# Two 16-head attentions: mask by matmul, two-bank reads, kept queries and a new order of steps

### Which function is being tuned?

```python
def _L0_attn_ref(x, Wq, Wk, Wv, Wo, bo):            # x: 2 x 1024 x 128, 16 heads of 8
    ...
    scores = jnp.einsum('bhqd,bhkd->bhqk', q, k)
    causal = jnp.tril(jnp.ones((n, n), dtype=bool))
    scores = jnp.where(causal, scores, -jnp.inf)
    attn = jax.nn.softmax(scores / np.sqrt(HD).astype(np.float32), axis=-1)
    ctx = jnp.einsum('bhqk,bhkd->bhqd', attn, v)
    ...
# in _L0_ffn_ref: 16 heads of 4, without a mask, over the same 1024 tokens of each batch
    scores = jnp.einsum('bhsk,bhtk->bhst', Q[..., :KPH], K) / math.sqrt(KPH)
    attn = jax.nn.softmax(scores, axis=-1)
    ao = jnp.einsum('bhst,bhtv->bhsv', attn, V)
...
x = _layernorm(x + _L0_attn_ref(...))
x = _layernorm(x + _L0_ffn_ref(...))
x = _layernorm(x + _L1_attn_ref(...))               # 16 heads of 64, another phase of the kernel
x = _layernorm(x + _L1_ffn_ref(...))
```

### Which lines change?

- The maxima and the small work use two pairs of banks in place of four single ones, and one reduction reads up to two banks. The mask of a diagonal block is added by a bf16 matmul of an identity and the mask into the same PSUM tile, after each head's score matmul; the mask-and-reduce instruction is gone.
- Queries are projected into their padded form once for each group of heads and kept; "top" computes only the maxima's rows, and VectorE adds them to the queries kept. Before, both were projected for each job and copied by ScalarE.
- One Exp covers up to two banks (`SHARES`: two heads, then one and one, where a head fills a bank; all four heads otherwise).
- The product with the reciprocals moves from GpSimd, which read a copy made by ScalarE, to VectorE, which reads PSUM.
- Two key chunks are weighed one right after the other; the ring of exponentials has four buffers in place of three.
- The order comes from a running count of VectorE's and ScalarE's own time.

```diff
+SHARES = {1: ((0, 2), (2, 1), (3, 1)), 2: ((0, 4),), 4: ((0, 4),)}
...
-        self.tiles = [(c, j, n) for c in self.chunks for n in (BANK // self.width(c),)
-                      for j in range(0, HG, n)]
-
-        self.maxima = [(c, x, j, n) for x in self.halves for c in range(qw // P)
-                       for n in (BANK // self.keys(c, x),) for j in range(0, HG, n)]
+        self.units = [(c, j, heads) for c in self.chunks for j, heads in SHARES[BANK // self.width(c)]]
+
+        self.maxima = [(c, x, j, heads) for x in self.halves for c in range(qw // P)
+                       for heads in (min(HG, 2 * (BANK // self.keys(c, x))),) for j in range(0, HG, heads)]
...
+    timed, ready, made = [], [], {}
+    vector, after = 0.0, {}
     for n, job in enumerate(jobs):
-        count = len(job.maxima)
-        timed += [(n - 1 + MAX_FROM + (MAX_TO - MAX_FROM) * (i + 0.5) / count, ("max", n, i)) for i in range(count)]
-        timed.append((n - 1 + TOP_AT, ("top", n, 0)))
-        for x in job.halves:
-            if (job.g, x) not in made:
-                made.add((job.g, x))
-                timed.append((n - 2 + KEYS_AT + 0.1 * x, ("keys", job.g, x)))
-        timed.append((n - 2 + KEYS_AT + 0.25, ("queries", n, 0)))
-
-
-        if n <= last - late:
-            timed += [(n + 2 + RECIPROCAL_AT, ("reciprocal", n, 0)), (n + INVERSE_AT, ("inverse", n, 0))]
+        if n >= 2:
+            vector = max(vector, ready[n - 2])
+        if job.g not in made:
+            made[job.g] = True
+            timed += [(vector - KEYS_AHEAD + 0.2 * x, ("keys", job.g, x)) for x in range(NB)]
+            timed.append((vector - KEYS_AHEAD + 0.1, ("queries", job.g, 0)))
+        before = vector - 1.0
+        for i, (c, x, j, heads) in enumerate(job.maxima):
+            timed.append((before, ("max", n, i)))
+            before, vector = vector, vector + heads * job.keys(c, x) * VECTOR_NS + VECTOR_FIXED
+        timed.append((vector + 0.4, ("top", n, 0)))
+        ready.append(vector + 2.0)
+    def weigh(at, n, c):
+        timed.append((at, ("weigh", n, c)))
+        if c < jobs[n].chunks[-1]:
+            return
+        timed.append((at + 1.3, ("out", n, 0)))
+        if n < len(jobs) - late:
+            timed.extend([(at + 7.0, ("reciprocal", n, 0)), (at + 13.0, ("inverse", n, 0))])
         else:
-            timed += [(n + at, (kind, n, 0)) for kind, at in (("sums", 1.6), ("spread", 1.7), ("pack", 1.8))]
+            timed.extend([(at + 2.2, ("sums", n, 0)), (at + 3.2, ("spread", n, 0)), (at + 4.4, ("pack", n, 0))])
+
+    scalar, lagging = 0.0, []
+    for n, job in enumerate(jobs):
+        if ready[n] > scalar + 2.0:
+            for chunk in lagging:
+                weigh(scalar + 1.5, *chunk)
+            lagging = []
+        scalar = max(scalar, ready[n])
+        before = scalar - 0.5
+        for i, (c, j, heads) in enumerate(job.units):
+            timed.append((before, ("score", n, i)))
+            if not j:
+                lagging.append((n, c))
+                if len(lagging) > LAG + 1:
+                    weigh(before, *lagging.pop(0))
+                    weigh(before, *lagging.pop(0))
+            before, scalar = scalar, scalar + heads * job.width(c) * SCALAR_NS + SCALAR_FIXED
+    for chunk in lagging:
+        weigh(scalar + 1.5, *chunk)
     return [s for _, s in sorted(timed, key=lambda x: x[0])]
-MAX_FROM, MAX_TO, TOP_AT, KEYS_AT, RECIPROCAL_AT, INVERSE_AT = -0.3, 0.7, 0.8, 0.0, 0.1, 2.6
 LAG = 2
+VECTOR_NS, VECTOR_FIXED, SCALAR_NS, SCALAR_FIXED, KEYS_AHEAD = 1.04e-3, 0.15, 0.83e-3, 0.17, 10.0
 WORK_STEPS = ("max", "top", "keys", "queries", "inverse", "sums", "spread", "pack")
-WORK, TILES = 4, 3
-RING, OUTPUTS = 3, 4
+WORK, TILES = 2, 3
+RING, OUTPUTS = 4, 3
...
-    banks = Banks(ph, [K.bank(i) for i in range(WORK)])
-    tiles = [K.bank(WORK + i) for i in range(TILES)]
-    o_ps = K.bank(WORK + TILES)
+    banks = Banks(ph, [K.psum[:, 2 * i:2 * i + 2, :] for i in range(WORK)])
+    o_ps = K.bank(7)
...
+    unit_banks, used = [], {b: -1 for b in range(TILES)}
+    for n, i in unit_no:
+        c, j, heads = jobs[n].units[i]
+        at, width = len(unit_banks), -(-heads // (BANK // jobs[n].width(c)))
+        first = min(range(TILES + 1 - width), key=lambda b: (max(used[x] for x in range(b, b + width)), b))
+        unit_banks.append((first, width, max(used[x] for x in range(first, first + width))))
+        used.update({x: at for x in range(first, first + width)})
...
+                if kind == "top":
+                    job, w = jobs[n], banks.filled(dve, work[s])
+                    own = qp[:, job.g, job.q0:job.q0 + job.qw]
+                    dve.tensor_tensor(own, w[:, 0, 0:job.qw], own.bitcast(F32), ALU.add).then_inc(banks.free[work[s][0]], 1)
+                if kind == "queries":
+                    w = banks.filled(dve, work[s])
+                    nq = max(job.q0 + job.qw for job in jobs)
+                    if nq > BANK:
+                        src, dst = w, qp[:, n, :].rearrange("p (x k) -> p x k", x=NB)
+                    else:
+                        src, dst = w[:, 0, 0:nq], qp[:, n, 0:nq]
+                    dve.tensor_copy(dst, src).then_inc(banks.free[work[s][0]], 1)
+                if kind == "inverse":
+                    w, qw = banks.filled(dve, work[s]), jobs[n].qw
+                    if n >= 2:
+                        dve.wait_ge(s_ctc[n % 2], 16 * HG * (n // 2))
+                    dve.tensor_tensor(ct[n % 2][:, 0:qw], oe[n % OUTPUTS][:, 0:qw], w[:, 0, 0:qw], ALU.mult)\
+                       .then_inc(banks.free[work[s][0]], 1)
...
-                    if job.diagonal(c, x):
-
-                        for h in range(heads):
-                            last_read = dve.tensor_tensor_reduce(
-                                w[:, keys * h:keys * h + keys], w[:, keys * h:keys * h + keys], K.maskq[:, BANK - keys:], -1.0, BIG,
-                                ALU.add, ALU.min, dst[:, h:h + 1])
+                    used = -(-heads // (BANK // keys))
+                    if heads // used == 1:
+                        src = w[:, 0:used, 0:keys]
+                    elif used == 1:
+                        src = w[:, 0, 0:heads * keys].rearrange("p (j k) -> p j k", k=keys)
                     else:
-                        last_read = dve.reduce_max(dst, w[:, 0:heads * keys].rearrange("p (j k) -> p j k", j=heads),
-                                                   AX.X, negate=True)
-                    last_read.then_inc(banks.free[work[s][0]], 1)
+                        src = w[:, :, 0:heads // used * keys].rearrange("p b (j k) -> p b j k", k=keys)
+                        dst = dst.rearrange("p (b j) -> p b j", b=used)
+                    dve.reduce_max(dst, src, AX.X, negate=True).then_inc(banks.free[work[s][0]], 1)
...
-                if kind in ("queries", "top"):
-                    job, w = jobs[n], banks.claim(pe, work[s])
-                    a = slice(job.q0, job.q0 + job.qw)
-                    if kind == "top" and len(job.halves) == 2:
+                if kind == "queries":
+                    w, nq = banks.claim(pe, work[s]), max(job.q0 + job.qw for job in jobs)
+                    for q0 in range(0, nq, BANK):
+                        a, cols = slice(q0, min(q0 + BANK, nq)), min(BANK, nq - q0)
+                        pe.matmul(w[:, q0 // BANK, 0:cols], hb.pick[:, 2, n], hb.hi[1][:, a], start=True, stop=False)
+                        last_pass = pe.matmul(w[:, q0 // BANK, 0:cols], hb.pick[:, 3, n], hb.lo[1][:, a], start=False,
+                                              stop=True)
+                    last_pass.then_inc(banks.full[work[s][0]], 1)
+                if kind == "top":
+                    job, w = jobs[n], banks.claim(pe, work[s])[:, 0, :]
+                    if len(job.halves) == 2:
                         pairs += 1
                         pe.wait_ge(s_mx, pairs)
-                    elif kind == "top":
-                        for unit in range(max(0, len(job.maxima) - WORK), len(job.maxima)):
+                    else:
+                        for unit in range(len(job.maxima) - WORK, len(job.maxima)):
                             banks.read(pe, work["max", n, unit])
-                    pe.matmul(w[:, 0:job.qw], hb.pick[:, 2, job.g], hb.hi[1][:, a], start=True, stop=False)
-                    last_pass = pe.matmul(w[:, 0:job.qw], hb.pick[:, 3, job.g], hb.lo[1][:, a], start=False,
-                                          stop=kind == "queries")
-                    if kind == "top":
-
-                        for c in range(job.qw // P):
-                            last_pass = pe.matmul(w[:, P * c:P * c + P], hb.mz[:, n % 2, c, :], K.identr[:], start=False,
-                                                  stop=c == job.qw // P - 1)
+
+                    for c in range(job.qw // P):
+                        last_pass = pe.matmul(w[:, P * c:P * c + P], hb.mz[:, n % 2, c, :], K.identr[:], start=True,
```

(96 more changed lines are left out.)

25 lines of the change are left out of this document (10 added, 15 removed).

### What does the profiler show before the change?

One profiled execution on the slowest core, in us unless ns is written; L12 is line 12 of the kernel. 1 busy time (PEld: TensorE's weight loads), 2 busy tenths in 40 slices (PEclk: granted clock), 3 DMA queues, 4 the chain that ended last, 5 costly groups with the idle time before them and its releaser, 6 DMA issues. The chain is left out here.

```text
span 468.2 us, 7398 instructions; the slowest of 8 cores (459.1 to 468.2 us)
## 1 busy us (share of the span) xinstructions
PE 406.2 (87%) x2493; PEld 251.6 (54%) x2493; DVE 281.8 (60%) x736; ACT 244.5 (52%) x473; POOL 92.2 (20%) x136
## 2 busy tenths in 40 slices
PE   6889999999999888776899997777799798997992
PEld 3445555555446544444566553764474544644892
DVE  2399987868446600436878710544949879673533
ACT  1425666767776552345267684547466333322653
POOL 5552001111123221200000000505001275510000
PEclk9899999999999897788899999699579999999898
DMA  7101121100000000000113500690525200000000
GB/s 167 20 25 45 46 44 26 27 5 6 5 7 5 12 2 1 0 0 5 47 41 94 142 4 4 200 292 11 136 45 134 47 1 1 1 1 0 2 1 11
DMA packets 25721, 19.45 MB, mean 42 GB/s; under 512 B 11380, under 2 KB 22452, under 8 KB 25300
## 3 DMA queue, kind: packets, MB, share of 16 engines
q1 hardware_dynamic: 25252, 17.81, 14.7%
q0 software_dynamic: 432, 1.18, 1.1%
HBM read 11.75 MB, written 1.18 MB: 28 GB/s over the span
## 5 line engine op out<-in xcount | busy, mean ns | idle before, releaser
L546 ACT ACTIVATE attn_pr<-psum 128x512 f32<-128x512 f32 (+1 forms) x216 | 112.5, 586 | 52.5 <-PE psum L677 52.3
L605 DVE TENSOR_REDUCE attn_mx<-psum 128x1 f32<-128x512 f32 x128 | 82.7, 686 | 18.1 <-PE psum L665 17.7
L665 PE MATMUL psum<-kpad,qp 128*128 128x512 f32 (+3 forms) x256 | 88.0, 398 | 6.3 <-DMA kpad<-attn_kc 2.5
L677 PE MATMUL psum<-qp,kpad 128*128 128x256 f32 (+3 forms) x320 | 80.6, 340 | 1.8 <-ACT attn_pr L546 1.3
L601 DVE CUSTOM_DVE_ANT_0 psum<-psum,maskq_sb 128x128 f32<-128x128 f32 (+3 forms) x128 | 59.3, 523 | 29.8 <-PE psum L665 29.6
L665 PEld LDWEIGHTS psum<-kpad,qp 128*128 128x128 f32 x256 | 44.7, 193 | 46.6 <-issue 30.2
L677 PEld LDWEIGHTS psum<-qp,kpad 128*128 128x128 f32 x320 | 53.7, 193 | 24.9 <-ACT attn_pr L546 14.2
L690 PE MATMUL psum<-attn_pr,v 128*32 128x256 f32 (+3 forms) x640 | 62.1, 460 | 0.4 <-POOL attn_pr L503 0.2
L503 POOL TENSOR_SCALAR_AFFINE_SELECT attn_pr<-attn_pr 128x512 f32<-128x512 f32 x32 | 20.3, 635 | 87.4 <-ACT attn_pr L546 87.4
L1282 ACT ACTIVATE attn_p<-psum 128x512 f32<-128x512 f32 (+3 forms) x40 | 17.9, 468 | 30.9 <-PE psum L1392 30.8
L510 POOL TENSOR_TENSOR attn_ct<-attn_oe,attn_inv 128x512 f32<-128x512 f32 (+1 forms) x7 | 7.8, 1121 | 125.6 <-ACT attn_inv L563 125.6
(11 more groups left out here) (184 smaller groups left out, 632.9 us busy)
## 6 DMA issues: line engine op xcount, KB each, us to landing
ex_w<-in_w SPq DMA_DIRECT2D x44, 128.0 KB, 2.7
kpad<-attn_kc SPq DMA_DIRECT2D x52, 64.0 KB, 2.0
pick<-in_pick POOLq DMA_DIRECT2D x1, 1024.0 KB
attn_qa<-attn_qa SPq DMA_DIRECT2D x2, 512.0 KB, 4.1
attn_kb<-attn_ka SPq DMA_DIRECT2D x2, 512.0 KB, 4.7
attn_values<-attn_vs SPq DMA_DIRECT2D x2, 512.0 KB, 4.5
ex_w<-attn_values SPq DMA_DIRECT2D x2, 512.0 KB
ex_w<-in_x SPq DMA_DIRECT2D x2, 256.0 KB, 4.7
```

The source lines that it names most:

```text
L546: act.activation(pr[chunk_no[n, c] % RING][:, j:j + heads, a:a + w], tiles[at % TILES][:, 0:heads * w].rearrange("p (j q) -> p j q", q=w), ...
L605: last_read = dve.reduce_max(dst, w[:, 0:heads * keys].rearrange("p (j k) -> p j k", j=heads), AX.X, negate=True)
L665: last = pe.matmul(w[:, keys * h:keys * h + keys], qp[:, job.g, q:q + P], kpad[:, job.g, j + h, BANK * x:BANK * x + keys], start=True, sto ...
L677: last = pe.matmul(tiles[at % TILES][:, job.at(c, h)], kpad[:, job.g, j + h, P * c:P * c + P], qp[:, job.g, job.q0 + a:job.q0 + job.qw], s ...
```

### How fast was the old version?

| What | Before |
|---|---|
| time, median of 2 runs | 485.46 us (474.76 and 496.17) |
| profiled execution: time; span | 469.95 us; 468.2 us |
| busy over the span: PE, DVE, ACT | 406.2, 281.8, 244.5 us |
| Exp (L546) of the causal attention | from about 38 to 182 us |
| Exp (L546) of the second attention | from 231 to 285 us |
| 130 to 150 us: PE, DVE, ACT busy | 19.63, 10.96, 14.21 of 20 us |
| 170 to 190 us: PE, DVE, ACT busy; PE clock | 16.52, 1.89, 6.63 of 20 us; 0.78 |
| 250 to 260 us: PE, DVE, ACT busy | 10.00, 7.90, 6.80 of 10 us |

### Did it help?

Run time went up by 13.3%.

The changed kernel takes 537.8 us (534.6 to 544.4 in 11 runs) against 475.2 us before in the same comparison, a ratio of 1.133 with a 95% interval of 1.128 to 1.137. It is slower by some 63 us.

The account below looks back on a forecast made before the run. VectorE was taken to bound only the causal attention's opening, TensorE the rest from about 50 us. Causal -7 - 4 + 14 - 8 - 3 (tail) = -8 us, second attention 3 to 4 us gained: 470 to 459 us, range 446 to 470.

Parts of the forecast that it names:

- TensorE bounds the attentions after the opening: Causal attention: VectorE bounds only the opening, TensorE from about 50 us on, with 127 us of work in about 158.
- Idle time of TensorE's middle, about 13 us, shrinks by 8 us with more loosely coupled engines: Middle of the causal attention: TensorE's idle 12%, about 13 us, shrinks by perhaps 8 us; entered as -8.
- ScalarE saves 7 us of fixed cost on its Exps: Causal attention: one instruction for up to two banks saves ScalarE about 7 us of fixed cost on 152 Exps.
- VectorE saves about 30 us of maxima: Causal attention: one instruction for up to two banks saves VectorE about 30 us on diagonal and plain maxima.
- The opening gives 6 to 8 us: Causal attention's opening, where VectorE ends the waits through some 30 us of maxima: gains 6 to 8 us.
- The masks cost 14 us: Causal attention: 128 added mask matmuls on TensorE, put at 0.11 us each, cost 14 us.
- The second attention gains 3 to 4 us: Second attention, without mask and with TensorE almost without gaps: an earlier start and saved passes give 3 to 4 us.
- The queries kept save TensorE 16 passes, 3.7 us: Causal attention: keeping the queries saves TensorE 16 passes, 3.7 us, entered as -4 in the sum.
- The strongest way to the other side: TensorE stalls on work pairs and double weighings while carrying masks; no idle time returns, 10 us of waits added: about 476 us.

### Why was the prediction wrong?

The prediction was a gain of about 12 us, to 459 us; the kernel became 63 us slower. **The main cause is that two-bank units were put on the same eight PSUM banks, which left too few slots for TensorE to work ahead.** With the Exps put back to one bank each, all else as changed, the kernel took 501.6 us in place of 537.8: 36 us, the largest part. With one-bank Exps and the order of before in both, giving the maxima and small work four single banks in place of two pairs took it from 504.8 to 481.1 us: another 24 us. Leaving the 128 mask matmuls out took it further to 470.5 us: 11 us. The new order itself accounts for -3 us once Exps are short, within the spread of the runs, and everything else for -4 us against the 474.3 us of the kernel before. The terms add up to 63 us by construction, as each is the step from one kernel to the next, and they depend on the sequence in which they are undone: the two-bank Exps alone cost the kernel before 20 us, not 36, and in the changed kernel the order of before alone gave back 17 us (520.4). No run gave two-bank Exps a fourth score bank, so that it is the count of slots, and not the length of the Exp, is read from TensorE's waits and not from a run.

The second attention splits into two parts, which answer to different causes:

| Kernel | First keys to first Exp, us | First to last Exp, us |
|---|---|---|
| before | 18.6 | 53.5 |
| before, with two-bank Exps | 19.3 | 59.5 |
| changed | 30.1 | 75.0 |
| changed, order of before | 23.8 | 61.5 |
| changed, one-bank Exps | 29.6 | 53.8 |
| changed, one-bank Exps and order of before | 23.3 | 56.4 |
| the same with single work banks | 19.0 | 52.6 |

The opening got longer by 11.5 us, and the Exps have no part in that: 6 us go with the new order and 4 with the paired work banks. The stretch of Exps got longer by 21.5 us. The serial loop of 1.85 us in place of 1.70 explains 5 us of it (32 chunks), as much as it cost in the kernel before (6 us); the rest appears only where two-bank Exps and the new order meet, and some of it is the clock (below).

Point by point:

- **TensorE bounds the attentions after the opening.** That fits the kernel before, in which TensorE was busy for 117.0 of the 120 us from 50 to 170 us, and the masks, which cost 10.6 us when the slots were those of before.
- **Idle time of TensorE's middle, about 13 us, shrinks by 8 us with more loosely coupled engines.** This is the step that failed, in sign. By busy time there were only 3 us of idleness to win from 50 to 170 us. Fewer and longer instructions were taken for looser coupling. What couples the engines is the number of PSUM units that can stand at once: three score units before; after, one full-width unit of two banks, since two such units need four banks and three are there. TensorE waited 43.6 us ahead of its score weights for the Exp, against 14.2 us before, and 13.6 us with one-bank Exps. Where ScalarE ran best in the second attention, it was a strict loop of 1.02 us of Exp and 0.83 us of waiting, 1.85 us a chunk where two Exps had taken 1.70. In the same way TensorE's maxima waited for VectorE: 21.9 us with two pairs of work banks, 7.3 us with four single ones.
- **ScalarE saves 7 us of fixed cost on its Exps.** In the causal attention it saved nothing: 112 Exps were busy for 77.8 us, 152 had been busy for 77.4. Two one-bank Exps back to back took 1.08 us, one two-bank Exp 1.02 us, and what little that gives was lost where Exps no longer followed each other without a gap.
- **VectorE saves about 30 us of maxima.** It saved 14.4 us, from 101.8 to 87.4. The 30 come out only when the reads of the accumulator (18.2 us) are added to the masked maxima (59.3 us), beside which they run: together these were busy for 61.4 us. The saving was worth little besides, since VectorE was not what ended the waits after 50 us.
- **The opening gives 6 to 8 us.** It was lost as well: the first Exp came at 38.6 us in place of 34.0. The first maximum started 4 us later, 10.1 us after the first keys' matmul, as keys and queries went through two slots one after another; before it was 6.3 us, and with four single slots 7.1 us. In the second attention the stretch from the first keys to the first Exp grew from 18.6 to 30.1 us.
- **The masks cost 14 us.** Nearly right: 10.6 us, or 0.08 us for each of 128.
- **The second attention gains 3 to 4 us.** It took 110 us in place of 76, more of the loss than the first. It had no mask, and before the change TensorE was busy there for 10.00 of 10 us from 250 to 260 us, which left little room for a wait. With one-bank Exps, the order of before and single work banks it took 76 us again.
- **The queries kept save TensorE 16 passes, 3.7 us.** No run shows this term by itself; it is inside the 4 us by which everything else was faster.
- **The strongest way to the other side** named the paired work slots, the masks and the double weighings, but priced all new waits at 10 us and left out the score banks: 476 us against 538.

A second effect came on top. The granted clock of the second attention fell from 0.96 to 0.80 of full speed. It was at 0.50, the lower of its two levels (1.2 GHz), from 250 to 270 us, before the first Exp of that attention (270.9 us), and back at 1.00 late in the Exps (us, then the busy time of PE, PEld, DVE, ACT and POOL, the clock, the DMA share and GB/s):

```profile
250.00:270.00 20.00, 17.88 (x38) 9.25 (x37) 13.22 (x14) 2.75 (x4) 0.00 (x0) 0.50 0.19 47
...
330.00:350.00 20.00, 14.78 (x173) 9.18 (x165) 2.02 (x8) 10.10 (x12) 0.00 (x0) 1.00 0.02 3
```

From 240 to 250 us, where the fall begins (0.69), TensorE was busy for 4.7 of 10 us, and for 3.3 us it stood still ahead of the second keys until ScalarE had emptied the first keys' banks. The two-bank Exps do not bring the fall: with them alone in the kernel before, the second attention ran at 0.96. It goes with the paired work banks. In the profiled cores the clock of the second attention was 0.80, 0.83, 0.90 and 0.91 in the four kernels with pairs, and 0.95 or 0.96 in the four with single banks. That is a coincidence over eight profiles and no test of the cause. The Trainium skill, "TensorE: Matmul & The Clock Gate", section "A second HAM failure mode: psum-queue depth-cycling", describes a kernel in which frequent small idles of TensorE between groups of matmuls make the clock swing between its two levels. The clock swings in this trace too, but the regular pauses of the Exp loop did not bring it down: from 330 to 350 us it stood at 1.00.

What the clock cost can be bounded from the same profile. Seven of the eight cores had a clock of 0.80 in the second attention and took 110 us for it; the eighth had 0.93 and took 104 us. So some 6 of the 34 us lost there are clock, and the rest is waiting.

The price of weighing two chunks in one go was not measured by itself. It is inside the order, which costs 17 us with two-bank Exps (537.8 against 520.4) and nothing that shows over the whole kernel with one-bank Exps.

### What carries over to other kernels?

Before making an instruction read two banks, count how many units of the new size fit in the banks it may use. With room for one, producer and consumer took turns here, and a chunk cost the sum of both (1.02 + 0.83 us). Room for two was not enough for the maxima: two pairs of banks cost 24 us against four single ones, as TensorE walks a static order and each wait of the maxima is a wait of everything behind it. Price what is saved from back-to-back rows (1.08 against 1.02 us here), not from the mean of one, and before adding rows of one engine, compare their sum with the busy time of that engine in the same window: 117.9 us of maxima don't fit in 108.0 us.

### What was not expected of the hardware?

- An Exp of 128x1024 from two banks took 1.02 us; two of 128x512 back to back took 1.08, and four took 2.06. Little fixed cost is left between queued Exps: one takes 0.60 us, queued ones start 0.49 us apart, and the second 512 columns of a two-bank Exp add 0.42 us (1.02 - 0.60). VectorE gained more: two reductions of 128x512 took 1.40 us, one of 128x1024 took 1.22. The Trainium skill, "Advanced Engine Details and Errata", section "TRN2 Errata", says that latency is exposed as a bubble between instructions of ScalarE and VectorE, and names a read over several PSUM banks among the ways around it. The trace agrees in direction: the bubble that was saved is 0.06 us on ScalarE and 0.18 us on VectorE for each pair.
- A bf16 mask matmul of 128 columns between two score passes, with its own weights, cost about 0.08 us where its row says 0.23 us: the durations of these matmuls overlap, and only the distance between starts adds up.
- Unchanged code after the attentions took 184.5 us in the profiled run in place of 179.2 (535.3 - 350.8 against 468.2 - 289.0). The profiled core's granted clock was 0.77 in the first half of that stretch (353 to 444 us), against 0.83 before (291 to 380 us); whether that is all of it is open.
